# Second attention of a two-layer block: the place of the mix between the two score products on TensorE

### What is the reference?

```python
def _L1_attn_ref(content, Wq, Wk, Wv):      # 16 heads of 8 columns
    b, n, d = content.shape
    Q = (content @ Wq).reshape(b, n, HEADS, HEAD_DIM)
    K = (content @ Wk).reshape(b, n, HEADS, HEAD_DIM)
    V = (content @ Wv).reshape(b, n, HEADS, HEAD_DIM)
    scores = jnp.einsum('bqhd,bkhd->bhqk', Q, K) / math.sqrt(HEAD_DIM)
    alpha = jax.nn.softmax(scores, axis=-1)
    causal = jnp.tril(jnp.ones((n, n), dtype=bool))
    alpha = jnp.where(causal, alpha, jnp.zeros((), dtype=alpha.dtype))
    return jnp.einsum('bhqk,bkhd->bqhd', alpha, V).reshape(b, n, d)
```

### What was edited?

In TensorE's list of each step the mix is issued ahead of the score product, no longer behind it. No instruction is added or removed, no other engine's order changes, and every product keeps its waits.

```diff
             for g in STEPS:
                 if 0 <= g + T_LEAD < NU:
                     turned_scores(g + T_LEAD)
-                if 0 <= g + S_LEAD < NU:
-                    scores(g + S_LEAD)
                 k, part = divmod(g - MIX_LAG, 4)
                 if 0 <= k < NU // 4:
                     mix(k, part)
+                if 0 <= g + S_LEAD < NU:
+                    scores(g + S_LEAD)
                 if (g - M_STEP) % MG == 0 and 0 <= (g - M_STEP) // MG < 2 * B:
                     max_rows((g - M_STEP) // MG)
```

### What does the profiler show before the change?

One profiled execution on the slowest core, in us unless ns is written; L12 is line 12 of the kernel. 1 busy time (PEld: TensorE's weight loads), 2 busy tenths in 40 slices (PEclk: granted clock), 3 DMA queues, 4 the chain that ended last, 5 costly groups with the idle time before them and its releaser, 6 DMA issues. The chain is left out here.

```text
span 1014.3 us, 29433 instructions
## 1 busy us (share of the span) xinstructions
PE 782.6 (77%) x11835; PEld 558.8 (55%) x11835; DVE 560.2 (55%) x1323; ACT 437.4 (43%) x1129; POOL 288.9 (28%) x367
## 2 busy tenths in 40 slices
PE   2279989979897989898429999726888898877644
PEld 1158777767775767786317777513444454433332
DVE  1548665654746565667533233214556887787653
ACT  0146645445453645454103333114775775555210
POOL 0401201111111202101730000053777666455420
PEclk7579998979897999989559999955897988898765
DMA  7241110101010111100246223014222211200000
GB/s 251 78 171 19 15 12 14 14 7 17 7 18 9 16 11 15 12 9 13 59 131 127 81 90 114 28 43 122 74 75 71 65 33 53 63 7 6 6 11 5
DMA packets 111733, 49.94 MB, mean 49 GB/s; under 512 B 77335, under 2 KB 104730, under 8 KB 110874
## 3 DMA queue, kind: packets, MB, share of 16 engines
q1 hardware_dynamic: 101954, 36.00, 15.1%
q10 hardware_dynamic: 7600, 7.88, 2.3%
q0 software_dynamic: 2048, 4.20, 1.5%
HBM read 34.40 MB, written 13.66 MB: 47 GB/s over the span
## 5 line engine op out<-in xcount | busy, mean ns | idle before, releaser
L705 ACT ACTIVATE probs<-bank,negmax 128x256 f32<-128x256 f32 x256 | 118.9, 472 | 61.4 <-DVE negmax L781 53.5
L781 DVE TENSOR_REDUCE negmax<-bank 128x2 f32<-128x512 f32 x128 | 87.6, 685 | 84.6 <-PE bank L514 84.2
L1812 DVE TENSOR_REDUCE L_negmax<-bank 128x2 f32<-128x512 f32 x128 | 88.0, 691 | 73.0 <-PE bank L1422 70.3
L547 PE MATMUL bank<-VT,pT 128*32 128x64 f32 (+1 forms) x7168 | 123.0, 216 | 1.9 <-DVE om L789 1.4
L712 ACT ACTIVATE pT<-bank 128x512 f32<-128x512 f32 x128 | 76.5, 598 | 105.6 <-PE bank L524 105.6
L547 PEld LDWEIGHTS bank<-VT,pT 128*32 128x32 f32 x7168 | 105.2, 113 | 24.9 <-issue 23.6
L1605 POOL TENSOR_TENSOR L_pT_masked<-L_pT,causal 128x512 f32<-128x512 f32 x64 | 84.5, 1323 | 57.1 <-ACT L_pT L1724 57.0
L508 PE MATMUL bank<-keys,Qc 64*128 64x256 f32 x512 | 80.1, 436 | 23.2 <-DMA Qr<-queries_dram 15.8
L514 PE MATMUL bank<-EK,Qr 128*128 128x128 f32 (+1 forms) x512 | 93.2, 329 | 0.0
L514 PEld LDWEIGHTS bank<-EK,Qr 128*128 128x128 f32 x512 | 77.1, 205 | 23.8 <-issue 23.8
L524 PE MATMUL bank<-ident,probs 128*128 128x128 f32 x512 | 82.6, 286 | 1.4 <-ACT pT L712 1.2
(11 more groups left out here) (240 smaller groups left out, 1304.9 us busy)
## 6 DMA issues: line engine op xcount, KB each, us to landing
Q<-qk_parts_dram SPq DMA_DIRECT2D x16, 288.0 KB
K<-qk_parts_dram SPq DMA_DIRECT2D x48, 96.0 KB
Qr<-queries_dram SPq DMA_DIRECT2D x256, 4.0 KB
G<-mod_rows_dram SPq DMA_DIRECT2D x2, 2048.0 KB, 9.2
W_sb<-in_W12T SPq DMA_DIRECT2D x8, 512.0 KB, 4.5
qk_parts_dram<-qk_parts SPq DMA_DIRECT2D x8, 384.0 KB, 2.7
expert_in<-zeros ACTq DMA_DIRECT2D x8, 320.0 KB, 3.4
xe<-expert_in SPq DMA_DIRECT2D x8, 320.0 KB, 3.2
```

What stands on the lines that cost most here:

```text
L547: mm = pe.matmul(O_bank[u % 2][rows, jj * P + at:jj * P + at + (QT * DH if at else 64)], pT[:, u % 2, jj, c, rows], vals, start=(n == 0 an ...
L705: a = act.activation(probs[:, u % 4, jj, :], S_bank[u % 4][:, jj * S:(jj + 1) * S], ACT.Exp, bias=negmax[:, u % 4, jj:jj + 1], accum_out=s ...
L781: dve.tensor_reduce(negmax[:, u % 4, :], S_bank[u % 4][:].rearrange("p (j n) -> p j n", j=2), AX.X, ALU.max, negate=True).then_inc(max_don ...
L1812: dve.tensor_reduce(negmax[:, i // MG % 2, :, i % MG], S_bank[i % NS][:].rearrange("p (c n) -> p c n", c=TB), AX.X, ALU.max, negate=True). ...
```

### How fast was the old version?

| | |
|---|---|
| time, median of three runs | 1013.16 us |
| profiled execution, its own time | 1016.14 us |
| profiled execution, span | 1014.3 us |
| mean granted TensorE clock over the span | 0.849 |
| busy over the span: TensorE, VectorE, ScalarE, GpSimd | 782.6, 560.2, 437.4, 288.9 us |
| score products (L1422), first and last start | 690.6 and 925.7 us |
| first attention, routing and experts | the stretch ahead of that |

### What was predicted before the run?

The prediction took TensorE to carry the pace. +4 for changes of kind, +1 for VectorE's later maximum and -3 for filled waits gave +2 us on 1013 us, forecast as 1014 us, 8 times in 10 between 1006 and 1022 us.

### Did it help?

New time over old: 1.0051, so slower.

The change makes the kernel a little slower: 1018.33 us, median of 20 runs (1012.37 to 1022.49), against 1013.88 us of the kernel before, also 20 runs. The ratio over all runs is 1.0051, with a 95% interval of 1.0031 to 1.007 (the two medians alone give 1.0044), which is 3 to 7 us on 1013.88 us. One further launch of the kernel before lasted 1754.38 us and is left out of every figure.

What follows compares the result with a forecast made beforehand.

Steps and rivals of the forecast that it cites:

- The premise: Where the change acts, TensorE carries the pace: busy 41.48 of 50 us, the other engines at most 38.14.
- The gain of 3 us: Ahead of the score product, the mix fills some 0.45 us of each of 14 waits, about 6 us; half expected.
- The loss of 4 us: On TensorE, one more bf16/fp32 change of about 0.08 us in roughly 80 steps with other work: about 6 us, 4 expected.
- The loss of 1 us: VectorE starts its row maximum some 0.4 us later in the step, mostly absorbed by its idle time; 1 us allowed.
- these waits out of reach: The keys-first product's waits for ScalarE, 14.4 us, stand ahead of the mix in both orders and stay.

### Why the prediction held in its range and was wrong in its reasons

The forecast was 1014 us with a range of 1006 to 1022, and slower by 2 us as a sum of +4, +1 and -3; 2 us on 1013 us are 1015, so the 1014 is not quite its own sum. The measured 1018.33 us lies in the range, and the side was right. No term of the sum held, so that the number lay in the range is luck: the range was wide, and terms that were wrong cancelled in part.

The times vary with TensorE's granted clock from launch to launch. "At equal clock" below is a difference with that taken out, by a slope of 0.40 us for each 0.001 of mean granted clock, fitted over 95 launches.

- *The premise: TensorE carries the pace, being busy 41.48 of 50 us.* It is an average. Ahead of the transposes of the rounded `hn` VectorE worked without idle time from 866 to 878.7 us in the kernel before, and TensorE waited 2.91 us for it.
- *The gain of 3 us, since the mix would fill the score product's waits for a row maximum.* It did not come. TensorE's waits there were 11.4 us before and 12.4 us after. The wait ends when VectorE is done with an earlier maximum and the rounding around it. Where VectorE sets the pace, to do the mix first only swaps the place of busy and idle time, and the work behind the score product then waits longer.
- *The loss of 4 us, by one more change between bf16 and fp32 products in steps with other work.* It was read from one gap of 0.08 us, taken as a price of any change of kind. At the full clock it does not exist: from one keys-first product to the next, with a feed-forward piece in the step, it was 2.18 us in the old order and 2.08 in the new one. The 0.08 us stand ahead of the mix in both orders, and the fp32 piece behind the score product starts 0.23 us after it, as a bf16 product did. At the lower clock (0.50 granted, 1.2 of 2.4 GHz), behind TensorE's wait for the rounded `hn`, one kind of step took 2.43 us against 2.20, in three of the sequences; that is well under the 4 us, and it is a part of the score product's lateness there.
- *The loss of 1 us, since VectorE starts its maximum 0.4 us later and its idle time mostly absorbs it.* This is the term that was mis-sized, and it holds the main cause. From the first transposes of a rounded `hn` to the last row maximum VectorE's waits for the score product grew from 25.0 to 27.4 us, and this stretch from 146.8 to 150.5 us. The time of the kernel grew by 4.0 ± 0.9 us at equal clock.

The main cause of the measured outcome: with the mix moved ahead, the score product comes later, and VectorE waits for it where VectorE has the least time to give, right behind a burst of rounding work that it did without idle time. Behind the transposes of one rounded `hn` the score product started after 0.91 us before and after 2.06 us with the masked mix ahead of it, and VectorE's wait for it went from 1.03 to 2.16 us. TensorE's own waits for VectorE, which grew from 46.5 to 53.3 us, are the other side of the same exchange and no direct measure of the loss: a part of their growth may be the quicker clock of that trace (0.854 against 0.849), and at the transposes themselves the distance to the last score product was 3.65 us in both kernels, set by VectorE alone.

Four changes bear on it. With the score product behind all other work of the step the kernel took 1027.14 us, 10.7 ± 1.7 us more at equal clock, and VectorE waited 36.8 us for the score product in that stretch instead of 25.0. With VectorE's rounding one step earlier under both orders, the new order was 2.4 ± 1.5 us slower at equal clock, and those waits were 18.6 us against 12.7. With four of VectorE's nine rounding operations left out under both orders, the new order was 3.5 ± 1.9 us slower, and the waits were 23.2 us against 20.3 at a granted clock of 0.99 in both. With the mix ahead of both score products these waits were 26.9 us, nearly as in the changed kernel, but the mix filled the keys-first product's waits for ScalarE (5.4 us left of 14.4), and the kernel took 1014.84 us, as before the change. The prediction had called these waits out of reach, which they are for the new order; that is why the change pays the price and gets nothing back.

Open ends are the exact size and a second contributor. The waits come from one trace of each kernel, and in traces of four orders the same work of VectorE took between 116.2 and 118.9 us. In the changed kernel VectorE's operations in that stretch took 1.0 us more (118.9 against 117.9 us): some of them met a mask of GpSimd otherwise than before, as a rounding operation of 1.53 us against 0.88 shows. Whether the order brings such meetings about or they fall by chance is not shown; between 690 and 930 us VectorE was busy for 171.56 us before and 171.85 us after, so they cannot carry the 4 us. Nor did any run part the mix's own length from the 0.24 us that the lower clock adds in a step.

### What carries over to other kernels?

Filling a wait pays only if the engine that waits also sets the pace there; in this kernel the filled waits for ScalarE paid and those for VectorE did not. Ask of each product on an in-order engine whom it releases, and whether that engine is then idle: here the product that feeds VectorE was best issued early, with the independent mix behind it. A wait that grew is not yet a loss. Look for the engine that has no idle time ahead of it, and then for what that engine waits for next. A kernel whose time follows the granted clock by several us from launch to launch is compared at equal clock, or by waits and distances, and not by two single traces.

### What did the runs show of the hardware?

The same operation of VectorE on the same tile took 0.52 us with GpSimd idle and 1.26 us beside a mask of GpSimd. Here is VectorE before, with GpSimd idle from 862.96 to 864.98 us:

```profile
864.34 0.52 DVE L1845 TENSOR_SCALAR mid_step_size<-mid_size 128x704 int32<-128x704 int32 x1
```

and VectorE after, with GpSimd's line under it:

```profile
864.13 1.26 DVE L1845 TENSOR_SCALAR mid_step_size<-mid_size 128x704 int32<-128x704 int32 x1
```

```profile
863.74 1.27 POOL L1605 TENSOR_TENSOR L_pT_masked<-L_pT,causal 128x512 f32<-128x512 f32 x1 [1.00 <-ACT L_pT L1724]
```

The operation started 0.39 us into a mask of 1.27 us and ended 0.38 us behind it. The Trainium skill, SBUF — State Buffer, section "SBUF: two separate sides", says that VectorE shares one of its port pairs with GpSimd as an exclusive lock, which VectorE takes in a mode that uses both pairs or with two inputs in SBUF, and that the later one is blocked until the earlier instruction ends. This trace agrees in kind, as the operation took 0.74 us longer; a full block to the mask's end and 0.52 us behind it would give 1.40 us, and 1.26 were measured. It shifts single sequences by about 1 us, and in the sum over 690 to 930 us VectorE's busy time hardly differs (171.56 and 171.85 us).

Idle time ahead of TensorE's weight loads says little of its products. In the changed kernel 83 weight loads of the score product show idle time put down to issue between 700 and 990 us:

```profile
PEld bank L1422 <- issue: 29.1, 83, 0.8
```

Still the score product starts 0.57 us behind a mix of denominators at the full clock, just as the keys-first product did before.
